# The late modulation rows as wide products in four column groups

## The diff under test

The condition, repeated to 32 columns, becomes the weights (cond_wide), and the rows of w_mod are the moving operand, 256 columns at a time. The four parts go to four groups of 32 PE columns and so to four groups of partitions of one psW bank, in the order ga, gb, sb, cb. The product of w_proj and the value bias is made in the same way, in the first group and the bank's other half. The transpose and its copy are gone; VectorE works on rows of 256 instead of short columns, the rows are stored by two DMAs, and b_proj is loaded once more as a row. The rows are read back in pieces of 1 KB or 2 KB where they were pieces of 512 bytes. gb is kept at full size, so that the last product's factor is 0.5 or 1.0 in place of 1.0 or 2.0. Nothing on Pool is changed.

```diff
+        add('dve', 0, 'mod_rows', (), [('pe', 0, 'mod_rows'), ('dve', 0, 'qk', 0, 0, 0)])
+        add('sp', 0, 'store_rows', (), [('dve', 0, 'mod_rows'), ('sp', 0, 'stack', 1, 0, 0)])
...
-        row_mods = dn_gated[0:B * ROWS * CC, 0:P]
+        b_proj_row = dn_gated[0:B, :]
+        row_mods = rows[:, 0:2, :]
+        cond_wide = hq_odd[:, 0, 0:CC * ROW_GROUP].rearrange("p (k m) -> p k m", k=CC)
+        gate_signs = tanh_g[0:2 * ROW_GROUP, 0, 0:C]
...
+                sp.dma_start(b_proj_row, b_proj.rearrange("(o n) -> o n", o=1).to_broadcast([B, C])).then_inc(
+                    loaded["b_proj"], 16)
...
             def store_rows(n):
-                wait_bank(sp, read, 0, ("rows_T",))
-                sp.dma_start(mod_dram, row_mods).then_inc(mod_stored, 16)
+                sp.wait_ge(rows_made, ROW_OPS)
+                wait_bank(sp, read, 0, ("mod_rows",))
+                sp.dma_start(mod_dram[:, 0:C], row_mods[:, 0, :]).then_inc(mod_stored, 16)
+                sp.dma_start(mod_dram[0:B, C:2 * C], row_mods[0:B, 1, :]).then_inc(mod_stored, 16)
 
             def load_rows(dst, n, first, loaded_rows):
                 count = dst.shape[1]
                 b = n % B
-                sp.wait_ge(mod_stored, 16)
-                of_batch = mod_dram.rearrange("(j b) p -> b j p", b=B)[b:b + 1, first * CC:(first + count) * CC, :]
-                sp.dma_start(dst.rearrange("p k (c q) -> p (k c) q", q=P), of_batch.to_broadcast([P, count * CC, P])
-                             ).then_inc(loaded_rows, 16)
+                sp.wait_ge(mod_stored, 2 * 16)
+                if first == 0:
+                    dst, of_batch = dst.rearrange("p k c -> p (k c)"), mod_dram[b:b + 1, :].to_broadcast([P, 2 * C])
+                elif first == 2:
+                    of_batch = mod_dram[:, 0:C].rearrange("(o g r) c -> o r g c", o=1, r=ROW_GROUP)[:, b, 2:4, :
+                        ].to_broadcast([P, 2, C])
+                else:
+                    dst, of_batch = dst[:, 0, :], mod_dram[ROW_GROUP + b:ROW_GROUP + b + 1, 0:C].to_broadcast([P, C])
+                sp.dma_start(dst, of_batch).then_inc(loaded_rows, 16)
...
+                dve.wait_ge(cond_made, 3)
+                for ck in range(CC):
+                    copied = nc.vector.tensor_copy(cond_wide[:, ck, :].rearrange("p (r b) -> p r b", b=B),
+                                                   cond_T[:, ck, :].unsqueeze(1).to_broadcast([P, ROW_GROUP // B, B]))
+                copied.then_inc(cond_made, 1)
...
             def mod_rows(n):
-
                 made = Chain(dve, rows_made, 0)
-                by_mod = row_cols[:, :, :, :]
-                merged = lambda ap: ap.rearrange("p k c b -> p k (c b)")
-                gates, raw_gates = merged(by_mod[:, 0:ROWS:ROWS - 1]), merged(ps_late[:, 0:MODS - 2:MODS - 3])
-                signs, sizes = merged(gate_signs[:, :, :, :]), merged(gate_sizes[:, :, :, :])
+                gates = slice(0, 2 * ROW_GROUP)
                 wait_bank(dve, written, 0, ("mod_rows",))
-                made.add(nc.vector.tensor_scalar(signs, raw_gates, 0.0, 2.0, ALU.is_ge, ALU.mult))
-                made.add(nc.vector.tensor_copy(gates, raw_gates)).done()
-                made.add(nc.vector.scalar_tensor_tensor(out=sizes, in0=gates, scalar=-1.0, in1=gates,
-                                                        op0=ALU.mult, op1=ALU.max)).done()
-                made.add(nc.vector.tensor_scalar(sizes, sizes, 0.25, None, ALU.max)).done()
-                made.add(nc.vector.scalar_tensor_tensor(out=gates, in0=signs, scalar=-1.0, in1=sizes,
-                                                        op0=ALU.add, op1=ALU.mult))
-                made.add(nc.vector.tensor_copy(by_mod[:, 2], ps_late[:, 1]))
-                made.add(nc.vector.tensor_scalar(by_mod[:, 3], ps_late[:, 2], 1.0, None, ALU.add)).done()
-                made.add(nc.vector.tensor_scalar(by_mod[:, 4], by_mod[:, 4], 0.5, None, ALU.mult))
-                nc.vector.tensor_tensor(proj_bias[:, :], bias_cols[:, 0, 3 * CC:4 * CC], ps_bias, ALU.add
+                made.add(nc.vector.tensor_scalar(gate_signs, ps_late[gates, 0, :], 0.0, 0.5, ALU.is_ge, ALU.subtract)).done()
+                made.add(nc.vector.scalar_tensor_tensor(out=row_mods[gates, 0, :], in0=gate_signs, scalar=4.0,
+                                                        in1=ps_late[gates, 0, :], op0=ALU.mult, op1=ALU.mult)).done()
+                made.add(nc.vector.scalar_tensor_tensor(out=row_mods[gates, 0, :], in0=row_mods[gates, 0, :],
+                                                        scalar=0.5, in1=gate_signs, op0=ALU.max, op1=ALU.mult))
+                for group in (2, 3):
+                    of = slice(group * ROW_GROUP, (group + 1) * ROW_GROUP)
+                    made.add(nc.vector.tensor_scalar(row_mods[of, 0, :], ps_late[of, 0, :], float(group - 2), None, ALU.add))
+                made.done()
+                dve.wait_ge(loaded["b_proj"], 16)
+                nc.vector.tensor_tensor(row_mods[0:B, 1, :], ps_late[0:B, 1, :], b_proj_row, ALU.add
                                         ).then_inc(bank_read(0, "mod_rows"), 1)
                 wait_bank(dve, read, 0, ("mod_rows",))
-                made.add(nc.vector.tensor_tensor(by_mod[:, 1], by_mod[:, 0],
-                                                 proj_bias[:, :].unsqueeze(2).to_broadcast([P, CC, B]), ALU.mult))
-                assert made.at == COL_OPS
-
-            def rows_T(n):
-                wait_bank(dve, written, 0, ("rows_T",))
-                nc.vector.tensor_copy(row_mods, ps_row_mods).then_inc(bank_read(0, "rows_T"), 1)
...
-                                               scalar=2.0 if in_silu(n, t) else 1.0, in1=rows[:, 4, :],
+                                               scalar=1.0 if in_silu(n, t) else 0.5, in1=rows[:, 4, :],
...
             def mod_rows(n):
+                pe.wait_ge(bias_made, 2)
+                pe.wait_ge(cond_made, 4)
                 pe.wait_ge(loaded["mod_rows"], 16)
+                pe.wait_ge(loaded["wproj"], 16)
                 wait_bank(pe, read, 0, free=("mod_rows",))
-                mod_products(0)
-
-            def mod_products(k):
-                for cc in range(CC):
-                    first = k * C + cc * P
-                    for ck in range(CC):
-                        nc.tensor.matmul(ps_late[:, k, cc, :], raw_rows[:, ck, first:first + P],
-                                         cond_T[:, ck, :], start=(ck == 0), stop=(ck == CC - 1))
-
-            def rows_more(n, j):
-                if j < MODS - 3:
-                    mod_products(j + 1)
-                    return
-                pe.wait_ge(bias_made, 2)
-                pe.wait_ge(loaded["wproj"], 16)
-                for cc in range(CC):
-                    for ck in range(CC):
-                        last = nc.tensor.matmul(ps_bias[:, cc:cc + 1], wproj[:, ck, cc * P:(cc + 1) * P],
-                                                v_bias[:, ck:ck + 1], start=(ck == 0), stop=(ck == CC - 1))
+                for ck in range(CC):
+                    for group, k in enumerate((0, 3, 1, 2)):
+                        of = slice(group * ROW_GROUP, (group + 1) * ROW_GROUP)
+                        nc.tensor.matmul(ps_late[of, 0, :], cond_wide[:, ck, :], raw_rows[:, ck, k * C:(k + 1) * C], start=(ck == 0), stop=(ck == CC - 1))
+                for ck in range(CC):
+                    last = nc.tensor.matmul(ps_late[0:ROW_GROUP, 1, :], v_bias[:, ck:ck + 1].to_broadcast([P, ROW_GROUP]),
+                                            wproj[:, ck, :], start=(ck == 0), stop=(ck == CC - 1))
                 last.then_inc(bank_written(0, "mod_rows"), 1)
-
-            def rows_T(n):
-                pe.wait_ge(rows_made, COL_OPS)
-                wait_bank(pe, read, 0, free=("rows_T",))
-                nc.tensor.transpose(ps_row_mods, row_cols[:, :, :, :].rearrange("p k c b -> p (k c b)"), ident[:, :]
-                                    ).then_inc(bank_written(0, "rows_T"), 1)
```

More of the change, by code:

```diff
@@ L31 @@
 ROW_TILE = 64
+ROW_GROUP = 32
 WARM_STAGES, WARM_PRODUCTS, HEAD_WARM = 11, 4, 4
@@ L59 @@
     "pe": (
[L60 to L65, removed]
+        "TTkkkqqVrVqmkssqssTssvrTssvvvqssqssvvrssVvvsswVssvvrswsvwsvwssvsrvsvsvsqssqTvssvwssvsswvssTsvvrv"
+        "ssVwvssqvssVwssvvsswwqssvwwssvrvsspssvvqqsvsvsspssvTxvssguTgssvrvssugvvssugssvvssVussvvssxhhssvv"
+        "rssvvgVssdqhssvvrssphqvvssduvvssgrussgqssvvpuqguxssvrvsshhvvssgugussvvrssvvdssvvvssrhhgvvvssduss"
+        "vvvssrgssvvvuxssvvsvvhsrspvvsshguguvvvssdhhsvrssvvgdussvvvssguvvsshxphvvvrssguvvssgudssvvvsshrhg"
+        "ssvvvdugssvvussvvhxpssvhrguvvvssgudhssvvvsshgvvssuguxvvvdhhkgugudphhkgudguhhkxdguguhhgckugkukhhd"
+        "dhhkd"),
     "act": (
@@ L71 @@
     "dve": (
[L72 to L75, removed]
+        "aNmiTTIaqqrqqcMTTrWcqWcrqyrWcwyWcawwrnWwycqWqycwTTwWrcyqwWwwnwarwqptwlxqXqpFyQtgunglxTrusXTyguog"
```

(31 more changed lines are left out.)

## The program it belongs to

```python
mod = (silu(c) @ wmod).reshape(16, 6, 1, 256)       # sa, ca, ga, sb, cb, gb
ga = (2 * (ga >= 0) - 1) * maximum(abs(ga), 0.25)   # gb in the same way
h = layernorm(x) * (1 + ca) + sa
x = x + ga * (attention(h @ w_attn + b_attn) @ w_proj + b_proj)   # 16 heads, causal
h = layernorm(x) * (1 + cb) + sb
x = x + gb * fp4_linear(silu(fp4_linear(h, w_gate)) * fp4_linear(h, w_up), w_down)
# x is (16, 1024, 256); fp4_linear rounds x and w to FP4 in blocks of 16, then x @ w.T; hidden size 704
```

## Baseline

| | |
|---|---|
| median of 3 runs | 359.52 us (359.1 to 361.55) |
| profiled execution, own time | 358.29 us |
| its span, slowest core | 356.5 us (cores 351.1 to 356.5) |
| PE busy | 338.9 us, 95% |
| DVE busy | 253.9 us, 71% |
| ACT busy | 251.9 us, 71% |
| POOL busy | 210.5 us, 59% |

### One profiled run, no edit

The page is one execution under the profiler, slowest core; times in us unless marked ns, Lnnn a source line. Parts: engine busy times, 40 slices in busy tenths (PEclk is TensorE's granted clock), DMA queues, the critical chain, the costliest instruction groups (busy, mean ns, idle before and its releaser), DMA issues. The chain is left out here.

```text
span 356.5 us, 8033 instructions; the slowest of 8 cores (351.1 to 356.5 us)
## 1 busy us (share of the span) xinstructions
PE 338.9 (95%) x2713; PEld 239.9 (67%) x2713; DVE 253.9 (71%) x532; ACT 251.9 (71%) x371; POOL 210.5 (59%) x342
## 2 busy tenths in 40 slices
PE   7999999989999999999999999999999999879892
PEld 7998563435554666767766767777786869777871
DVE  2653699877766886367688569977877898986560
ACT  8546899999999998776577877767678585232220
POOL 1135567342265548967887688786766858754520
PEclk9999899999999999999999999999999999998997
DMA  6967666336453140243653040002002001000001
GB/s 163 306 173 161 129 178 138 100 81 148 116 132 78 26 112 2 62 90 103 141 118 80 20 108 10 9 11 60 10 5 81 6 6 40 29 31 0 2 11 59
DMA packets 27574, 27.97 MB, mean 78 GB/s; under 512 B 8678, under 2 KB 19588, under 8 KB 27524
## 3 DMA queue, kind: packets, MB, share of 16 engines
q1 hardware_dynamic: 27524, 27.36, 30.9%
HBM read 10.30 MB, written 2.11 MB: 35 GB/s over the span
## 5 line engine op out<-in xcount | busy, mean ns | idle before, releaser
L1335 ACT ACTIVATE prob<-psS 128x1024 f32<-128x1024 f32 (+2 forms) x160 | 144.6, 944 | 25.1 <-PE psS L1900 22.0
L1159 POOL TENSOR_SCALAR_AFFINE_SELECT prob<-prob 128x128 f32<-128x128 f32 (+1 forms) x176 | 67.6, 413 | 51.6 <-ACT prob L1335 50.5
L1920 PE MATMUL psY<-prob,v_ones 128*17 128x256 f32 (+1 forms) x960 | 76.4, 429 | 0.8 <-ACT prob L1335 0.4
L1857 PE MATMUL psW<-wgu,xqT 128*128 128x352 f32 x384 | 71.1, 331 | 2.4 <-DVE hqT L1670 0.9
L1857 PEld LDWEIGHTS psW<-wgu,xqT 128*128 128x128 f32 x384 | 60.8, 188 | 7.9 <-issue 4.6
L1900 PE MATMUL psS<-qst,kst 64*128 64x256 f32 (+1 forms) x480 | 61.0, 352 | 1.8 <-ACT prob L1335 1.7
L1900 PEld LDWEIGHTS psS<-qst,kst 64*128 64x128 f32 x480 | 35.6, 187 | 36.7 <-issue 20.1
L1920 PEld LDWEIGHTS psY<-prob,v_ones 128*17 128x17 f32 x960 | 20.4, 96 | 32.7 <-issue 13.3
L1225 POOL TENSOR_TENSOR arena<-arena,h_scales 128x64 f32<-128x64 f32 (+1 forms) x30 | 28.3, 944 | 2.3
L887 DVE SCALAR_TENSOR_TENSOR arena<-arena,by_blocks 128x704 f32<-128x704 f32 (+1 forms) x30 | 27.1, 905 | 1.0
L1857 PE MATMUL psW<-wdown,hqT 128*128 128x256 f32 x204 | 26.6, 282 | 0.5 <-DVE hqT L1674 0.4
(11 more groups left out here) (153 smaller groups left out, 518.4 us busy)
## 6 DMA issues: line engine op xcount, KB each, us to landing
kst<-parts_k SPq DMA_DIRECT2D x48, 128.0 KB, 2.5
qst<-parts_q SPq DMA_DIRECT2D x48, 128.0 KB, 2.6
x_norm<-x SPq DMA_DIRECT2D x4, 512.0 KB, 5.9
x_res<-x SPq DMA_DIRECT2D x8, 256.0 KB, 2.8
out<-x_res SPq DMA_DIRECT2D x8, 256.0 KB, 2.2
y_all<-y_raw SPq DMA_DIRECT2D x48, 32.0 KB, 2.0
y_all<-w_mod SPq DMA_DIRECT2D x1, 1024.0 KB, 12.8
rows<-mod_dram SPq DMA_DIRECT2D x4, 256.0 KB, 3.5
```

The lines of the kernel that those rows point to most:

```text
L1159: ins = nc.gpsimd.affine_select(out=tile, in_=tile, compare_op=ALU.is_ge, fill=0.0, base=0, pattern=[[0, places], [1, P]], channel_multipl ...
L1335: nc.scalar.activation(weights(n, sg, g, kb, r), score_banks(n, sg, g, kb, r), ACT.Exp, scale=D ** -0.5).then_inc(exped, 1)
L1857: last = nc.tensor.matmul(out_ap, *((a, w) if weight_moves else (w, a)), start=(i == 0), stop=(i == len(todo) - 1))
L1920: last = nc.tensor.matmul(psY[j * M:j * M + D + 1, off:off + w], v_ones[:, kb, g * GH + j, :], weights(n, sg, g, kb, r)[:, t, i * w:(i + 1 ...
```

## Forecast, written ahead of the run

The prediction took TensorE to bound the kernel: 359.5 us, less 2.8 of its net work, less 0.7 from the clock, plus 0.6 of waiting, gave 356.6 us, with a range of 353.8 to 360.6.

## Timing with the edit

The kernel now needs 0.51% more time.

The changed kernel is slightly slower: 362.11 us against 360.74 us (medians, each of 20 runs; before was run again beside it). The ratio of time after to time before is 1.0051, 95% interval 1.0026 to 1.0075, so about 1.8 us; it leaves out executions in which a die ran slow (385 and 391 us after, for example), which the medians hold.

A forecast was written before the change was run, and what follows sets the result against it.

The forecast's parts named there:

- That TensorE bounds this kernel: TensorE, busy 338.9 of 356.5 us and never idle between 26 and 40 us, was claimed to set the kernel's time.
- whatever work it loses there: TensorE work removed between 26 and 40 us, where the change acts, was claimed to let all that follows move forward.
- TensorE's removed and added work, 4.7 and 1.9 us: Narrow products and transpose removed, 4.7 us; wide products added, 1.9 us; TensorE was to lose 2.8 us net.
- The clock, of which 0.7 us was to come back: Half clock at 36 to 38 us: denser products might keep it up and return 1 to 1.5 us; 0.7 counted.
- VectorE's stage, 2.8 us against 1.3: VectorE's ten short column instructions, 1.3 us, were to become seven on rows of 256, 0.4 us each, 2.8 in all.
- 0.6 us of waiting for hT: TensorE, arriving 3 us earlier, was to wait 0.6 us for VectorE's next work, the hT of the second half.
- The way to a slower time that was named: Engine orders fit less well, VectorE's longer stage and weight rounding hold scores and projections: 362 us; slower by over 1%: 0.17.

## Review

### Why the prediction was wrong

The main cause of the outcome, a time 1.0051 of before: VectorE's stage keeps the PSUM bank of the row products for 2.7 us where it kept it for 1.2, and TensorE, which needs that bank next, stands 1.6 to 2.7 us for it on every core and runs at the lower clock for some microseconds around that wait. Only lengthening VectorE's stage in the kernel before, by 1.8 us, gave 1.0035 (1.0005 to 1.0065) and a wait of 0.7 to 2.7 us. Moving that stage into VectorE's idle time in the changed kernel took the wait and the loss away, 0.9987 (0.9952 to 1.0022).

- That TensorE bounds this kernel, and that whatever work it loses there moves all that follows forward: this step failed. It was argued from the busy time of 95% and from the absence of idle time around the change. Both were true of the core that was read (two others waited 0.94 us for the bank), and neither meant what it was read as. With VectorE's stage moved into idle time, 2.9 us less of TensorE's work made the stretch from the last projections ahead of the first scores to the first copy of attention sums only 0.5 us shorter. Part of the reason stands in the diff: all the wide products lie ahead of the first scores (1.8 us), where 1.7 us of narrow ones lay, so that nothing was taken away there, and all that was removed lay behind ScalarE's first exponential. With 2.7 us of the removed products put back behind the first scores, the kernel took 0.9993 of before against 0.9987 without them, and from the first exponential to the first copy of attention sums 11.7 us against 11.6 on the cores whose clock held, 0.15 us more. There ScalarE's exponentials and copies set the pace (one break of 0.22 us in 11 us), and ahead of the first scores the DMA that stacks q does: with the row products moved away from there, TensorE waited 1.78 us for it. The Trainium skill (Perfetto Trace Analysis, Identifying the Most-Contended Engine) says that the busy share of matmuls is not a good measure of how near TensorE is to its limit, because they are pipelined. How near to that limit TensorE came no run here shows; they show that 2.7 us more of products fitted into the same stretch.
- TensorE's removed and added work, 4.7 and 1.9 us: right in size. The wide products took 1.82 us.
- The clock, of which 0.7 us was to come back because it fell "right behind the narrow products": wrong. With the narrow products back the granted clock was 1.00 from 30 to 45 us on all eight cores; in the changed kernel, without them, it was 0.68 to 0.91 from 25 to 45 us. With the wide products moved behind the first scores, and VectorE's stage early, it was 1.00 on seven cores. So neither kind of product decides it. On the core with a 2.66 us wait shown above it fell from 1.00 to 0.50, and read 0.50 still from 38 to 40 us, where TensorE was busy throughout. The Trainium skill (TensorE: Matmul & The Clock Gate, What's actually happening) says that the array's clock is 1.2 GHz after idleness and 2.4 GHz after sustained activity; the fall around the wait agrees, but others came without idleness. In the kernel before, the two cores that waited 0.94 us held 1.00, and the six that were idle for less than 0.1 us read 0.91 (on core 5, never idle, 0.61 and 0.54 from 32 to 36 us). Why is open.
- VectorE's stage, 2.8 us against 1.3: nearly right in size, 3.1 us of busy time measured, 3.3 from start to end. The Trainium skill (VectorE: DVE Perf Modes, The TRN2 errata) gives 120 cycles and one per element for reading PSUM, by which 256 elements would take an estimated 0.39 us; the trace shows 0.41 to 0.44.
- What that costs, 0.6 us of waiting for hT, VectorE's next work, with TensorE 3 us early: this step failed too. It was the wrong wait, and four times too small (median 2.4 us), and TensorE came 0.6 us earlier (1.0 on cores 4 to 7), not 3. The prediction followed VectorE's output, and looked at its next work. What bound was the input that it holds: the bank that TensorE's transposes of x_norm reuse three holders later, as three banks are held in turn. The order strings and the three banks showed that before the run, and two cores of the kernel before already waited 0.94 us at this very place. With the stage moved ahead of the weight scales, 2 us earlier, the wait was 0.6 us or none, and the time 0.9997 (0.9963 to 1.0031).
- The way to a slower time that was named, orders that fit less well and VectorE's longer stage, was near the mark in mechanism, though what it named as held, scores and projections, stood behind transposes that waited for a bank. It was held to be the less likely case. That it named 362 us and 362.11 was measured is in part luck: it started from 359.5 us, and the kernel before took 360.74 when run again beside the change. The range ended at 360.6 us.

### What to carry to other kernels

Before counting work that is taken from an engine as time gained, ask what the engine's next work would wait for if it came earlier (a DMA, another engine, a buffer): a timeline without gaps can still be full of slack. When a rewrite moves work from a matrix engine to an elementwise one, count how long each PSUM bank is held, from the product to the last read, and put the reading stage into idle time ahead of the stages that reuse the bank. Here one letter in an order string decided between a loss of half a per cent and none.

### What the runs showed of the hardware

- An instruction of VectorE on 2 partitions of 256 elements took as long as one on 64: 0.41 us at line 1485 and at line 1475. Eight columns on 128 partitions took 0.16 us. Turning short columns into long rows multiplied the time of an instruction by 2.6, though only two rows of each group are read again.
- Four groups of 32 columns ran beside each other: eight products of 256 columns in float32 (16 instructions) took 0.86 us to the next start, and two such products in a single group 0.96 us (25.29 to 26.25).
- The granted clock fell to 0.50 on a core that waited 2.66 us, and the two stretches of 2 us behind it, in which TensorE was always busy, still read 0.50 and 0.58. A fall needs no wait: in the kernel before, core 5 was busy without a break from 22 to 50 us and read 0.61 and 0.54 from 32 to 36 us.
- What a lower clock goes with: with VectorE's stage moved early, the stretch from the first exponential to the first copy of attention sums took 11.3 to 11.9 us on the five cores that read 1.00 from 25 to 45 us, 12.1 and 12.4 on the two at 0.91, and 13.0 on the one at 0.83.
